# Layer 0's expert weights held in SBUF and copied per tile by ScalarE, and the second half of hT written ahead of a batch's rows, in a two-layer graph and mixture-of-experts kernel

## The chip, the core and the metric

The kernel runs on one core of one Trainium2 chip. The time is device microseconds of one execution. Its engines are TensorE (PE; PEld is its weight load), VectorE (DVE), ScalarE (ACT) and GpSimd (POOL); SyncE (SP) issues most DMAs, POOL issues the indirect ones.

## The reference, cut to what matters

The input is 8 graphs of 1024 nodes with 128 features. Two layers follow, each a graph step and then a top-2 mixture of 8 experts, all with a residual:

```
x = x + L0_gnn(layernorm(x), adj)   # h = x W + b; h' = leaky_relu(adj h, 0.2)
                                    # c = sigmoid(gate(x, h')); c x + (1 - c) h'
x = x + L0_ffn(layernorm(x))        # hidden size 256
x = x + L1_gnn(layernorm(x), adj)   # h = x W + b; a = adj h; where(a > 0, a, alpha a)
x = x + L1_ffn(layernorm(x))        # hidden size 512
# ffn: logits = x Wr + br; the two best experts e of 8, softmax weights w
#      y = sum over the two of w_e * (gelu(xn W1[e] + b1[e]) W2[e] + b2[e])
```

## The kernel before, in words

Each layer l has two stages on every engine, `graph(l)` and `experts(l)`, one after the other in each engine's own program. Nothing reorders them: each engine runs its instructions as they are written, and semaphores tie the engines together.

**Graph stage.** The loop runs over 8 batches b (one graph each). PE multiplies the adjacency (4 MB per batch, two buffers `adj0` and `adj1`, loaded by SP one batch ahead) with `h` in two halves of 8 matmul calls (`aggregate`, L708). ACT copies each half out of PSUM into `hpc` (`acc_evac`, L549, in layer 1 L551 and L552). DVE makes the activated half of `hT` from it (`hT_evac`, L1062 in layer 0, L1065 in layer 1). PE turns `hT` back into rows with the gate and router columns (`hp_rows`, L721): group 0 after the first half, groups 1 and 2 after the second. In between PE does the next batch's transposes (`t1`, L677, which waits for ACT's `ln1`, L490) and its `h_rows` (L692), which DVE moves into `h` (`h_evac`, L1053).

DVE's program of one batch b from 2 on is: the second half of hT for batch b-1, `route_2(b-2)` (weights and row numbers `idx`, L1107 to L1120), `combine(b-1)` and in layer 0 `gate(b-1)`, statistics, the first half of hT for b, the norms, `route_1(b-1)` (ending in the one-hot matrix `M`, L1098) mixed with `h_evac(b+1)`, and `rows(b-1)` (L1178, in layer 1 only, L1181 to L1183), which finishes the rows that are sent. `combine` reads what `hp_rows` wrote; in layer 0 it leads through the gate's exponential (ACT L533), the blend (ACT L540) and `ln1` (ACT L490) to the next `t1`. `ranks` on PE (L732, L734) needs `M`, and `route_2` needs `ranks`.

POOL sends the rows of each batch to their expert's region in DRAM, 16 indirect DMAs a batch (`send`, L1412), once `idx` is there (`batch_ready`).

**Expert stage.** 71 tiles of 256 rows. SP loads a tile's rows (`zrb`, a ring of 12, L431) once the tile 12 earlier has been given back; PE transposes them (L803), DVE scales them (`z_evac`, L1342), PE multiplies with W1 (`up`, L822), ACT applies gelu (L626), PE multiplies with W2 (`down`, L839), ACT adds the bias (`yt`, L634), PE transposes back (L854), DVE weighs the rows (`y_evac`, L1361, a ring of 8), and POOL gives them back with two indirect DMAs (`give_back`, L1423). PE runs `up(i)`, `turn_back(i-3)` and `down(i-2)` in one turn of its loop. POOL begins to give back when it has sent the last batch of the graph stage.

In layer 0 each tile has its own weights loaded: `load_tile_weights(i, e)` issues two DMAs of 128 KB into slot i % 8 of `w1mem` and `w2mem` (L357), in SP's program ahead of the next tile's rows, and waits for `down(i - 8)`. The first 8 are issued as the stage starts, and SP reads the tiles' experts (`owner`) itself. `zr_in` counts the rows and both weights together. From tile 31 on SP also loads layer 1's weights, from tile 47 on layer 1's first adjacency, and at tiles 59, 60, 65 and 66 the results of the first two batches (`yin`, L331), which DVE adds up beside the last tiles (`ahead`, L1020, L1022, L915 to L955) for layer 1's first norms. ACT writes layer 1's high weight parts at tiles 39 to 46 (`weight_hi`, L561) and the first `ln1` of layer 1 at tile 66.

## Time and profile before

| | us |
|---|---|
| median of 3 runs (884.55 to 889.13) | 887.02 |
| the profiled execution | 884.09 |
| its span | 882.3 |

| engine | busy us | share of the span |
|---|---|---|
| PE | 720.6 | 82% |
| DVE | 645.1 | 73% |
| POOL | 571.8 | 65% |
| ACT | 443.0 | 50% |

No engine is busy all the time, and the shares are means over four stages with different limits: layer 0's graph stage (to about 212 us on PE), its expert stage (to about 423), layer 1's graph stage (to about 613) and its expert stage (to about 850), and a short end. What a change is worth is read from the waits inside each stage. Idle gaps of 0.30 us between POOL's indirect DMAs are its own issue time and no waits.

### The profile page before, as it was taken

The numbers are of one execution on the slowest core, as the hardware profiler recorded it, in microseconds if no ns is written. First come the engines' busy times: TensorE is split into PE (matmuls) and PEld (weight loads), VectorE is DVE, ScalarE is ACT, GpSimd is POOL, SyncE is SP. The second block draws the span as 40 slices with busy tenths as digits, with TensorE's granted clock in tenths as the row PEclk, the third lists the DMA queues.
The fourth block names the chain that finished last, engine by engine and source line by source line (L and its number), as shares of the span: only waits on it lengthen the run. The fifth ranks groups of instructions, "written<-read, shape, count | busy, mean of one in ns | idle before, by whom it ended". The sixth has DMA issues, their size and how long they took to land.

```text
span 882.3 us, 16212 instructions
## 1 busy us (share of the span) xinstructions
PE 720.6 (82%) x4348; PEld 525.3 (60%) x4348; DVE 645.1 (73%) x2136; ACT 443.0 (50%) x1026; POOL 571.8 (65%) x544
## 2 busy tenths in 40 slices
PE   4898888883768799978989888883889999999940
PEld 3554444442656687856545454542679889998830
DVE  5477777788524346465688989678979889998884
ACT  2255555554425456444645545426556666666620
POOL 0006777767777777775206777767778878788871
PEclk9999999996979999998999999996999999999985
DMA  9548777652559899992598986742124454446637
GB/s 367 228 180 301 276 286 257 234 178 90 157 172 259 255 330 339 350 335 98 224 349 321 334 337 260 264 141 76 44 66 124 121 152 146 148 119 201 202 115 276
DMA packets 116038, 192.14 MB, mean 218 GB/s; under 512 B 16304, under 2 KB 78512, under 8 KB 115952
## 3 DMA queue, kind: packets, MB, share of 16 engines
q1 hardware_dynamic: 97520, 151.23, 51.0%
q0 software_dynamic: 17280, 35.69, 11.4%
q10 hardware_dynamic: 1152, 4.19, 1.2%
q8 instruction: 40, 0.66, 0.3%
q14 instruction: 46, 0.38, 0.1%
HBM read 138.82 MB, written 52.23 MB: 217 GB/s over the span
## 4 chain that ended last, share of the span: by engine, by line
POOL 32%; PE 28%; issue 12%; DVE 11%; DMA 8%; ACT 4%; SPq 4%; POOLq 0%; DVEq 0%; ACTq 0%
POOL yq L1423 22%; PE bank L708 16%; POOL zq L1412 11%; PE bank L692 3%; ACT n L490 2%; PE bank L822 2%; PE bank L677 2%; DMA zrb<-zq 2%; SPq L357 2%; PE bank L839 2%; DMA yq<-adj,zrb 2%; PE bank L721 2%; ACT dif L540 2%; DMA yin<-yq 2%; DMA yq<-dif,zrb 1%
## 5 line engine op out<-in xcount | busy, mean ns | idle before, releaser
L1412 POOL DMA_INDIRECT zq<-zrow,idx x256 | 260.1, 1016 | 201.6 <-DVE idx L1120 123.8
L708 PE MATMUL bank<-adj,h 128*128 128x512 f32 x512 | 235.5, 600 | 1.1 <-DVE h L1053 1.1
L1423 POOL DMA_INDIRECT yq<-adj,zrb x144 | 156.5, 1087 | 47.3 <-issue 41.8
L1423 POOL DMA_INDIRECT yq<-dif,zrb x140 | 155.0, 1107 | 43.9 <-issue 40.2
L708 PEld LDWEIGHTS bank<-adj,h 128*128 128x128 f32 x512 | 93.6, 194 | 90.5 <-issue 88.9
L626 ACT ACTIVATE adj<-bank,b1tab 128x256 f32<-128x256 f32 x284 | 111.7, 475 | 45.8 <-PE bank L825 38.5
L825 PE MATMUL bank<-adj,w1mem 128*128 128x256 f16 x852 | 107.3, 277 | 1.3 <-DVE adj L1344 1.3
L626 ACT ACTIVATE adj<-bank,params 128x256 f32<-128x256 f32 x142 | 59.6, 471 | 91.6 <-PE bank L822 91.4
L844 PE MATMUL bank<-adj,w2mem 128*128 128x256 f16 x852 | 104.7, 273 | 0.9 <-DVE adj L1353 0.9
L634 ACT ACTIVATE adj<-bank,params 128x256 f32<-128x256 f32 x142 | 67.4, 475 | 60.8 <-PE bank L844 43.4
L844 PEld LDWEIGHTS bank<-adj,w2mem 128*128 x852 | 83.0, 98 | 10.8 <-issue 1.5
L1353 DVE TENSOR_TENSOR adj<-adj 128x1024 f16<-128x1024 f32 x71 | 87.0, 1225 | 2.4
L825 PEld LDWEIGHTS bank<-adj,w1mem 128*128 x852 | 81.2, 99 | 11.3 <-issue 2.0
L822 PE MATMUL bank<-adj,w1mem 128*128 128x256 f32 x284 | 77.5, 397 | 9.1 <-DVE adj L1342 9.0
L1342 DVE TENSOR_SCALAR adj<-bank,params 128x256 f32<-128x256 f32 x71 | 38.5, 542 | 57.8 <-PE bank L803 57.8
L839 PE MATMUL bank<-adj,w2mem 128*128 128x256 f32 x284 | 75.4, 389 | 0.0
L721 PE MATMUL bank<-idw,hT 128*128 128x137 f32 (+1 forms) x256 | 42.9, 318 | 30.9 <-DVE hT L1065 19.2
L1361 DVE TENSOR_SCALAR dif<-bank,zrb 128x128 f32<-128x128 f32 x140 | 42.4, 344 | 25.3 <-PE bank L854 24.8
L854 PE MATMUL bank<-params,adj 128*128 128x128 f32 x284 | 55.7, 278 | 5.7 <-ACT adj L634 3.3
L822 PEld LDWEIGHTS bank<-adj,w1mem 128*128 128x128 f32 x284 | 50.7, 199 | 15.1 <-DVE adj L1342 10.7
L721 PEld LDWEIGHTS bank<-idw,hT 128*128 128x128 f32 x256 | 37.5, 217 | 36.5 <-DVE hT L1065 21.6
L1361 DVE TENSOR_SCALAR adj<-bank,zrb 128x128 f32<-128x128 f32 x144 | 43.6, 344 | 18.4 <-PE bank L854 17.8
(212 smaller groups left out, 1041.8 us busy)
## 6 DMA issues: line engine op xcount, KB each, us to landing
adj<-in_adj_dram SPq DMA_DIRECT2D x60, 1024.0 KB, 10.0
zrb<-zq SPq DMA_DIRECT2D x142, 130.0 KB
yin<-yq SPq DMA_DIRECT2D x18, 512.0 KB, 8.7
w1mem<-in_w_dram SPq DMA_DIRECT2D x71, 128.0 KB
w2mem<-in_w_dram SPq DMA_DIRECT2D x71, 128.0 KB
xs<-x SPq DMA_DIRECT2D x16, 512.0 KB, 7.9
xin<-xs SPq DMA_DIRECT2D x12, 512.0 KB, 11.0
adj<-yq SPq DMA_DIRECT2D x10, 512.0 KB, 5.2
```

Of the source, the lines that this page charges most:

```text
L626: ins = act.activation(stage[l].h32[k if l else i % 4][:, 256 * c:256 * c + 256], hid_ps[k][c // 2][:, 256 * (c % 2):256 * (c % 2) + 256], ...
L634: act.activation(stage[l].yT[i % 2], yT_ps[:, 0:TILE], ACT.Identity, bias=col(f"b2_{l}")[:, ds(e, 1)], scale=1.0 / WSCALE if l else 1.0).t ...
L708: ins = pe.matmul(acc[hf][:, :], h[j][:, t, 0:D], adjs[(b + l) % 2][:, t, 512 * hf:512 * hf + 512], start=(t == 0), stop=(t == T - 1))
L721: ins = pe.matmul(hpb[g][:, (t - a) * WX[l]:(t - a + 1) * WX[l]], hT[:, t * P:t * P + P], idx_w[l][:, :], start=True, stop=True)
L822: ins = pe.matmul(o, w1f[:, i % WRING, c * P:c * P + P], zTe[k], start=True, stop=True)
L825: ins = pe.matmul(o, w1q[:, ds(e, 1), w, c * P:c * P + P], zTe[k][:, 256 * v:256 * v + 256], start=(n == 0), stop=(n == 2))
L839: ins = pe.matmul(yT_ps[:, 0:TILE], w2f[:, i % WRING, c * P:c * P + P], stage[0].h32[i % 4][:, 256 * c:256 * c + 256], start=(c == 0), sto ...
L844: ins = pe.matmul(yT_ps[:, 0:TILE], w2q[:, ds(e, 1), w, c * P:c * P + P], h16[i % 4][:, v, 256 * c:256 * c + 256], start=(c == 0 and n == ...
L1353: tt_(o[:, 1, 0:n], buf.h32[k][:, 0:n], o[:, 0, 0:n], ALU.subtract).then_inc(y.h16, 1)
L1361: ins = V.tensor_scalar(buf.ye[i % YRING][:, s, :], y_ps[:, s * P:s * P + P], zr[i % ZRING][:, s, D + 1:D + 2], None, ALU.mult)
L1412: pool.indirect_dma_start(out=zq[l], out_offset=bass.IndirectOffsetOnAxis(ap=idx[b % 2][:, t, k:k + 1], axis=0), in_=zrow[b % 2][:, t, k, ...
L1423: pool.indirect_dma_start(out=yq[l], out_offset=bass.IndirectOffsetOnAxis(ap=zr[i % ZRING][:, s, D:D + 1].bitcast(u32), axis=0), in_=stage ...
```

## The change

Layer 0's weights for all 8 experts are loaded once, by two DMAs of 1 MB that SP issues in the graph stage behind batch 2 (`load_weights`), into `wall`, a half of the memory that was `w1mem` and `w2mem`. ACT copies one tile's 512 columns at a time from there into a ring of 4 slots in `adj0` (`copy_weights`), two tiles ahead, and PE's `up` waits for that copy and reads the slot. SP's loads per tile, its reads of `owner` and its waits for `down` go. ACT reads its tiles' experts 8 tiles ahead of before. On DVE, `hT_evac(b, 1)` moves from the start of batch b+1 to just ahead of `rows(b-1)` in batch b.

```diff
-WRING = E
+WRING = 4
...
-        wmem = [sb(f"w{i}mem", [P, E * 2 * max(HID)], f16) for i in (1, 2)]
...
+        wmem = sb("wmem", [P, E * 4 * HID[1]], f16)
+        wall = wmem[:, 0:E * 4 * HID[0]].bitcast(f32).rearrange("p (e n) -> p e n", e=E)
...
+                self.w = [piece(2048 + 2 * HID[0] * i, 2048 + 2 * HID[0] * (i + 1)) for i in range(WRING)]
...
-            def load_tile_weights(i, e):
-
-                if i >= WRING:
-                    sp.wait_ge(LY[0].yT_ps, i - WRING + 1)
-                for w, src in ((w1f, w1_0), (w2f, w2_0)):
-                    sp.dma_start(w[:, i % WRING, :], src[ds(e, 1), :, :]).then_inc(zr_in[i % ZRING], 16)
+            def load_weights():
+
+                for k, src in enumerate((w1_0, w2_0)):
+                    sp.dma_start(wall[:, :, k * HID[0]:(k + 1) * HID[0]], src.rearrange("e p n -> p e n")).then_inc(LY[0].w_in[0], 16)
...
                     if b < NB - 3:
                         load_x(l, b + 3)
+                    if l == 0 and b == 2:
+                        load_weights()
...
-                    if l == 0 and WRING <= k < NTILES:
-                        if k % 8 == 0:
-                            e = numbers(owner, k, E - 1, mybir.EngineType.SP)
-                        load_tile_weights(k, e[k % 8])
...
+                def copy_weights(i, e):
+                    if i >= WRING:
+                        act.wait_ge(y.yT_ps, i - WRING + 1)
+                    act.activation(stage[0].w[i % WRING], wall[:, ds(e, 1), :], ACT.Copy).then_inc(y.w_copied, 1)
+
+                e = numbers(owner, 0, E - 1, mybir.EngineType.Activation)
+                if l == 0:
+                    act.wait_ge(y.w_in[0], 32)
+                    copy_weights(0, e[0])
+                    copy_weights(1, e[1])
                 for i in range(NTILES):
-                    if i == EARLY:
+                    if i == EARLY - 8:
                         act.wait_ge(s_late, 3 * (l + 1))
...
                     gelu(i, e[i])
                     if i >= 2:
                         yt(i - 2, e[i - 2])
+                    if l == 0 and i + 2 < NTILES:
+                        copy_weights(i + 2, e[i + 2])
...
                     pe.wait_ge(y.zt_done, i + 1)
+                    if l == 0:
+                        pe.wait_ge(y.w_copied, i + 1)
...
                 for b in range(NB):
                     first, second = b < NB - 2, b >= 1
-                    if second:
-                        hT_evac(b - 1, 1)
                     if b >= 3:
                         write(route_2(b - 2))
...
                     write(route_1(b - 1), *([h_evac(b + 1)] if b < NB - 1 else []),
                           *([first_tables(l)] if b - 2 == EARLY_B - 1 else []))
+                    hT_evac(b, 1)
                     write(rows(b - 1))
                 last = NB - 1
-                hT_evac(last, 1)
                 write(route_2(last - 1))
```

For batches 0 and 1 the moved call lands where it stood in the order of instructions; it stands earlier in batches 2 to 7, six times in each layer.

VectorE before, layer 1, a batch of the graph stage from the end of `route_1` (`M`) to the start of `route_2` (`rt_w`); L1178 to L1183 are `rows`, L1065 is the second half of hT:

```order
L1098 TENSOR_TENSOR M<-oh 128x64
L1178 TENSOR_TENSOR zrow<-z,zrow 128x8x128
L1181 COPY zrow<-zrow 128x8x256
L1182 CAST zrow<-tid 128x16
L1183 TENSOR_SCALAR tid<-tid 128x16
L1065 SCALAR_TENSOR_TENSOR hT<-hpc,nalpha 128x512
L1107 TENSOR_SCALAR rt_w<-rt_e 128x8
```

VectorE now, the same place (line numbers are 6 higher):

```order
L1104 TENSOR_TENSOR M<-oh 128x64
L1071 SCALAR_TENSOR_TENSOR hT<-hpc,nalpha 128x512
L1184 TENSOR_TENSOR zrow<-z,zrow 128x8x128
L1187 COPY zrow<-zrow 128x8x256
L1188 CAST zrow<-tid 128x16
L1189 TENSOR_SCALAR tid<-tid 128x16
L1113 TENSOR_SCALAR rt_w<-rt_e 128x8
```

The half of hT now has one instruction of the batch ahead of it, M, where it had five; what stands from `rt_w` on has the same instructions ahead of it as before. In layer 0 the same place has L1181 to L1183 only.

ScalarE before, layer 0's expert stage, in the middle of the tiles: gelu (L626, two halves) and the bias of the tile two back (L634); the ISA rows move a register:

```order
L626 ACTIVATE adj0<-bank4,params 128x256
L634 ISA
L634 ACTIVATE adj0<-bank6,params 128x256
L626 ISA
L626 ACTIVATE adj0<-bank0,params 128x256
```

ScalarE now, the same place (gelu is L619, the bias L627, the copy L633):

```order
L619 ACTIVATE adj0<-bank4,params 128x256
L627 ISA
L627 ACTIVATE adj0<-bank6,params 128x256
L633 ISA
L633 ACTIVATE adj0<-wmem 128x512
L619 ISA
L619 ACTIVATE adj0<-bank0,params 128x256
```

One copy of 128x512 and a register move stand between the bias and the next tile's gelu.

SyncE before, layer 0's expert stage, from one tile's rows to the next's and over the store of x3:

```order
L431 DMA zrb<-zq0 128x2x130
L357 ISA
L357 DMA w1mem<-in_w1_0_dram 128x256
L357 DMA w2mem<-in_w2_0_dram 128x256
L364 DMA xs0<-x3_1 128x1024
L431 ISA
```

SyncE now:

```order
L429 DMA zrb<-zq0 128x2x130
L364 DMA xs0<-x3_1 128x1024
L429 ISA
L429 DMA zrb<-zq0 128x2x130
L429 ISA
```

The rows of the next tile are queued behind the last tile's rows alone; 142 weight loads have gone from here.

## Rows read from the trace of the kernel before

**Rows 1.** The page, the chain that ended last, by line.

```profile
POOL yq L1423 22%; PE bank L708 16%; POOL zq L1412 11%; PE bank L692 3%; ACT n L490 2%; PE bank L822 2%; PE bank L677 2%; DMA zrb<-zq 2%; SPq L357 2%; PE bank L839 2%; DMA yq<-adj,zrb 2%; PE bank L721 2%; ACT dif L540 2%; DMA yin<-yq 2%; DMA yq<-dif,zrb 1%
```

**Rows 2.** POOL's timeline, graph stages: start, duration, what, idle before and its releaser.

```profile
110.97 0.96 POOL L1412 DMA_INDIRECT zq<-zrow,idx  x1 [1.52 <-DVE idx L1120]
179.26 0.96 POOL L1412 DMA_INDIRECT zq<-zrow,idx  x1 [3.14 <-DVE idx L1120]
...
536.26 0.96 POOL L1412 DMA_INDIRECT zq<-zrow,idx  x1 [1.52 <-DVE idx L1120]
582.43 0.96 POOL L1412 DMA_INDIRECT zq<-zrow,idx  x1 [4.48 <-DVE idx L1120]
```

**Rows 3.** POOL's timeline in layer 0's expert stage, first and last.

```profile
241.67 0.96 POOL L1423 DMA_INDIRECT yq<-adj,zrb  x1 [0.31 <-issue]
...
426.47 0.95 POOL L1423 DMA_INDIRECT yq<-dif,zrb  x1 [0.30 <-issue]
```

**Rows 4.** The tile yq on POOL from 241 to 300, landing of the give-backs.

```profile
DMA to landing us min/median/max: 2.4/2.7/3.7
```

**Rows 5.** The timeline of one batch in layer 0's graph stage.

```profile
129.24 0.69 DVE L1181 COPY zrow<-zrow 128x1024 f32<-128x1024 f32 x1
130.25 0.69 DVE L1062 SCALAR_TENSOR_TENSOR hT<-hpc 128x512 f32<-128x512 f32 x1
131.00 1.43 PE L721 MATMUL bank<-idw,hT 128*128 128x137 f32 x10 [1.23 <-DVE hT L1062]
132.44 0.28 DVE L1143 TENSOR_TENSOR gl<-h,bank 128x3 f32<-128x3 f32 x3
140.26 0.66 PE L677 MATMUL bank<-params,n 128*128 128x128 f32 x4 [1.82 <-ACT n L490]
```

**Rows 6.** The timeline of one batch in layer 1's graph stage.

```profile
507.82 1.22 DVE L1178 TENSOR_TENSOR zrow<-z,zrow 128x1024 f16<-128x1024 f32 x1
510.00 0.75 DVE L1065 SCALAR_TENSOR_TENSOR hT<-hpc,nalpha 128x512 f32<-128x512 f32 x1
510.80 1.96 PE L721 MATMUL bank<-idw,hT 128*128 128x136 f32 x10 [2.45 <-DVE hT L1065]
512.56 7.37 PE L708 MATMUL bank<-adj,h 128*128 128x512 f32 x14
```

**Rows 7.** PE's timeline: the batch before that one, and layer 0's tiles.

```profile
489.32 1.43 PE L721 MATMUL bank<-idw,hT 128*128 128x136 f32 x10 [2.44 <-DVE hT L1065]
490.58 6.17 PE L708 MATMUL bank<-adj,h 128*128 128x512 f32 x14
...
408.97 1.95 PE L822 MATMUL bank<-adj,w1mem 128*128 128x256 f32 x4 [2.49 <-DVE adj L1342]
```

**Rows 8.** Windows: length, busy of PE, PEld, DVE, ACT, POOL, PEclk, DMA share, GB/s.

```profile
80.00:85.00 5.00, 4.96 (x24) 2.64 (x23) 3.19 (x15) 1.71 (x5) 3.42 (x4) 1.00 0.43 65
...
489.32:510.80 21.48, 18.98 (x81) 10.79 (x82) 19.43 (x80) 10.66 (x24) 15.68 (x16) 1.00 0.92 350
...
331.00:361.00 30.00, 28.55 (x164) 23.97 (x164) 17.54 (x43) 18.50 (x41) 22.69 (x25) 1.00 1.02 351
```

**Rows 9.** ACT's timeline in layer 0's tiles.

```profile
321.25 0.84 ACT L626 ACTIVATE adj<-bank,params 128x256 f32<-128x256 f32 x2 [0.68 <-PE bank L822]
322.26 0.47 ACT L634 ACTIVATE adj<-bank,params 128x256 f32<-128x256 f32 x1 [0.17 <-PE bank L839]
```

**Rows 10.** Groups by line, shapes: busy, mean ns.

```profile
L561 ACT ACTIVATE w2mem<-zrow 128x512 f16<-128x512 f32 x4 | 2.4, 612 | 0.0
L529 ACT ACTIVATE zrow<-z 128x1024 f16<-128x1024 f32 x8 | 8.5, 1057 | 0.3
```

**Rows 11.** The timeline at the end of layer 0's expert stage.

```profile
388.68 0.42 SPq L331 DMA_DIRECT2D yin<-yq  x1
394.23 2.48 DVE L1020 TENSOR_TENSOR xin<-xin,yin 128x1024 f32<-128x1024 f32 x2 [2.71 <-DMA yin<-yq]
397.23 2.07 PE L822 MATMUL bank<-adj,w1mem 128*128 128x256 f32 x4 [4.04 <-DVE adj L1342]
```

More of the change, by code:

```diff
@@ L117, in moe_gnn @@
         b1tab = sb("b1tab", [P, E * CH[1]])
-        wmem = [sb(f"w{i}mem", [P, E * 2 * max(HID)], f16) for i in (1, 2)]
-        w1f, w2f = (m[:, 0:E * 2 * HID[0]].bitcast(f32).rearrange("p (e n) -> p e n", e=E) for m in wmem)
-        w1q, w2q = (m[:, 0:E * 2 * HID[1]].rearrange("p (e k n) -> p e k n", e=E, k=2) for m in wmem)
+        wmem = sb("wmem", [P, E * 4 * HID[1]], f16)
+        wall = wmem[:, 0:E * 4 * HID[0]].bitcast(f32).rearrange("p (e n) -> p e n", e=E)
+        w1q, w2q = (wmem[:, :].rearrange("p (e m k n) -> p e m k n", e=E, m=2, k=2)[:, :, m, :, :] for m in range(2))
         ident16 = sb("ident16", [P, P], f16)
@@ L243, in __init__ @@
                 self.zt_ready, self.zt_done, self.hps, self.gelu = s("zt_ready"), s("zt_done"), s("hps"), s("gelu")
-                self.hhi, self.h16 = s("hhi"), s("h16")
+                self.hhi, self.h16 = (s("hhi"), s("h16")) if l else (None, None)
+                self.w_copied = None if l else s("w_copied")
                 self.yT_ps, self.yT_done, self.y_ps, self.y_done = s("yT_ps"), s("yT_done"), s("y_ps"), s("y_done")
@@ L261, in arrived @@
         def arrived(l, i):
-            return 48 * uses(0, i) if l == 0 else 48 * uses(1, i) - 32 * (i // ZRING + 1)
+            return 16 * uses(l, i)
         def sent(b):
@@ L406, in experts @@
                 sp.wait_ge(s_early, 2 * (l + 1))
-                if l == 0:
-                    e = numbers(owner, 0, E - 1, mybir.EngineType.SP)
-                    for i in range(WRING):
-                        load_tile_weights(i, e[i])
                 for j in range(2):
@@ L432, in experts @@
                         .then_inc(zr_in[i % ZRING], 16)
-                    k = i + 1
-                    if l == 0 and WRING <= k < NTILES:
-                        if k % 8 == 0:
-                            e = numbers(owner, k, E - 1, mybir.EngineType.SP)
-                        load_tile_weights(k, e[k % 8])
                     k = i - PADS_AT
@@ L635, in yt @@
                                    bias=col(f"b2_{l}")[:, ds(e, 1)], scale=1.0 / WSCALE if l else 1.0).then_inc(y.yT_done, 1)
-                e = []
+                def copy_weights(i, e):
[7 more added lines that the diff above has]
+                    copy_weights(1, e[1])
                 for i in range(NTILES):
-                    if i == EARLY:
+                    if i == EARLY - 8:
                         act.wait_ge(s_late, 3 * (l + 1))
-                    if i % 8 == 0:
-                        e += numbers(owner, i, E - 1, mybir.EngineType.Activation)
+                    if i % 8 == 0 and i + 8 < NTILES:
+                        e += numbers(owner, i + 8, E - 1, mybir.EngineType.Activation)
                     gelu(i, e[i])
@@ L821, in up @@
                         if l == 0:
-                            ins = pe.matmul(o, w1f[:, i % WRING, c * P:c * P + P], zTe[k], start=True, stop=True)
+                            ins = pe.matmul(o, stage[0].w[i % WRING][:, c * P:c * P + P], zTe[k], start=True, stop=True)
                             continue
@@ L838, in down @@
                         if l == 0:
-                            ins = pe.matmul(yT_ps[:, 0:TILE], w2f[:, i % WRING, c * P:c * P + P],
+                            ins = pe.matmul(yT_ps[:, 0:TILE], stage[0].w[i % WRING][:, HID[0] + c * P:HID[0] + c * P + P],
                                             stage[0].h32[i % 4][:, 256 * c:256 * c + 256],
@@ L1220, in graph @@
                         write(route_2(0))
+                        hT_evac(1, 1)
                         continue
@@ L1235, in graph @@
                             write(stats_1(0, 3))
+                        hT_evac(0, 1)
                         continue
```

## The prediction

> **What bounds the kernel now.** I read four views in this order. The chain of waits by line [rows 1] says where to look: POOL's two lines of indirect DMAs, giving back (L1423) and sending (L1412), hold a third of the span, PE's aggregation a sixth. The share of the weight loads (L357) is 2%. So most of what SP and the DMA engines do less after this change lies beside something.
>
> Next POOL's timeline. In both graph stages POOL starts batches late because `idx` is late: 1.52 us at 110.97 (two more batches look the same), 3.14 at 179.26, 1.52 at 536.26, 4.48 at 582.43 [rows 2], of which 0.30 each is POOL's own issue gap. From 179.26 it runs almost without a wait to the end of layer 0: it gives back from 241.67 to 426.47 [rows 3], 142 DMAs at 0.96 + 0.30 = 1.26 us, 2.53 us a tile. Layer 0's tiles are POOL's. In layer 1 the same holds from 582.43 to its last give-back near 864; what comes before 582.43 is not.
>
> Third, the timelines of one batch. In layer 0 the second half of hT starts at 130.25, behind `rows` (129.24), and PE waits 1.23 us for it (131.00). But `combine` (gl, 132.44) is DVE's work after both; gate, blend and `ln1` follow, and PE waits again, 1.82 us, for that `ln1` at 140.26 [rows 5]. In layer 1 the wait for hT is 2.45 us, from 507.82 to 510.75 DVE does `rows` and hT, and PE has no second wait behind it: its 14 matmuls run on [rows 6]. PE is the loop there, with POOL and DVE close: of 21.48 us POOL is busy 15.68 + 16 x 0.30 = 20.5, DVE 19.43 [rows 8].
>
> Fourth, the hand-over at layer 0's end, which POOL does not set: DVE waits 2.71 us for the results that SP asked for at 388.68, goes on at 394.23, and PE's tile 65 starts at 397.23 after 4.04 us idle; its clock is low there (2.07 us for four matmuls) [rows 11]. Between 331 and 361 the DMA engines are full, 1.02 [rows 8].
>
> **The sum** is made against the profiled execution, 884.09 us (span 882.3 and 1.8 around it). That is 2.9 below the median 887.02, so the forecast for the runs is the median plus the sum.
>
> *The weight loads, layer 0's tiles.* 142 DMAs of 128 KB and their issues go, 18.6 MB. POOL hides nearly all of it: 71 tiles x 2.53 us stay. What is left is the hand-over. SP issues the results of batch 1 at tile 66, for which the give-back of tile 54 must have landed. POOL ends that tile at 241.67 + 55 x 2.53 = 380.8, 0.6 later with one long DMA; a give-back lands in 2.7 us where the DMA engines are not full [rows 4], so about 384.5 in place of 388.68. The load took 5.5 us among full engines; with less traffic I take 4.5. DVE then goes on at 389 instead of 394.23: **-5.1**. Bounds: 0 (the same DMAs, the same times) and -8 (landing in 2.4, the load in 3).
>
> *The copies.* 71 on ACT. The trace has no such copy; the nearest row is a copy and scale of 512 columns from SBUF, 0.612 us, and one of 1024 takes 1.057 [rows 10]. I take 0.61, bounds 0.6 and 1.06. A tile on ACT is then 0.84 + 0.17 + 0.47 [rows 9] + 0.61 + about 0.06 of gaps = 2.15 us, just what fits before the next gelu (the wait for PE is 0.68 now), and under POOL's 2.53. Behind a copy on ACT stand the next tile's gelu, for which PE's `down` waits two tiles later, and at tile 66 `ln1`, for which DVE waits in the hand-over: one copy on that path, **+0.6**. Eight tiles also have `weight_hi` (0.6 to 0.7) and take some 3.0 on ACT, 8 x 0.5 = 4 us late in all; the cover is PE's lead over POOL, which the ring of 12 allows and which the lighter DMA load lets PE keep. Without that cover POOL would wait up to 4 us, and PE's end of the stage come as much later. At the start two copies (1.3 us) stand before the first gelu; POOL gives back 27 us later, so 0.
>
> *The one load.* 2 MB behind x of batch 5. At the 351 GB/s that full engines moved some 6 us of all of them. The DMA share is 0.43 from 80 to 85 [rows 8], when one batch's loads are through and the next adjacency has just been asked for: the load fills that hole, 0; bound +1.
>
> *hT in layer 1.* Six times hT goes ahead of `rows`, 2.2 us. PE's loop gets that much shorter, until POOL or DVE holds it. POOL's end can gain only its waits after the first moved batch: 1.22 before 536.26 and 4.18 before 582.43, **-5.4**. The batch at 513 has none. Then POOL is continuous to its end. Bounds -6.6 and -2 (DVE has only 1 to 2 us of idle a batch).
>
> *hT in layer 0.* Six times `rows` is 1.0 us. On DVE the swap changes nothing for `gl`: the same instructions stand ahead of it. PE gets hT 1.0 us earlier and then waits 1.0 longer for `ln1`: 2.83 in place of 1.82, in four batches (those with a moved hT and a next `t1`). Price on the path by itself: 0. But this longer wait has a price of its own in the clock. After waits of 2.44 to 2.49 PE's clock fell in some cases and not in others: at 489.32 it kept the high clock (10 matmuls 1.43, then 14 in 6.17), at 510.80 not (1.96 and 7.37, so 1.73 us more), nor at 408.97 (1.95 for four) [rows 6, 7]. Of five waits of this length in layer 1 three ended low; after waits of 1.82 none did. In layer 0 the matmuls behind `ln1` are the loop (`t1`, aggregation, `h_rows`, `h_evac`, `route_1`, `idx`), so a fall counts in full, and POOL waits for `idx` in each of these batches. I take 2.5 falls of four: 2.5 x 1.75 = **+4.4**, bounds 0 and +7.
>
> The Trainium skill (TensorE: Matmul & The Clock Gate, Part 1) says the array's clock has two states, 1.2 and 2.4 GHz, set by how busy PE has been lately, so that hiding one wait and lengthening another is not neutral. By that rule the sum is the one above; without it, it would be 4.4 less, which is the first rival. Rows 6 and 7 agree with it: 1.96 against 1.43 us.
>
> Sum: -5.1 + 0.6 - 5.4 + 4.4 = **-5.5 us**: 878.6 in a profiled execution, 881.5 for the median.
>
> **The rivals.**
>
> *No fall of the clock in layer 0.* For: the wait of 2.83 stands alone among long matmul runs, while those of layer 1 have a short `ranks` and 0.9 us of idle ahead. Against: its length is above all that ended low. Then -9.9: 877.1.
>
> *The hand-over gains nothing.* DVE may be held by something else at tile 63 to 66, by ACT's added copies or by the results' landing, which depends on POOL's give-backs more than on the weights. For: POOL, not the loads, times SP's step 66. Against: 388.68 is 4 us later than POOL alone explains. Then -5.4 + 4.4 + 0.6 = -0.4: 886.6.
>
> *Slower: the clock in layer 0.* The price of a fall was read where other work stood beside it. Here the whole stretch from `t1` to `h_rows`, some 8 us from 117.9 to 126.1, is PE's alone. If PE stays low for most of it, a batch costs up to 8 us; at 5 us in four batches +20, so -9.9 + 20 = +10: 897. It decides for slower from (9.9 + 4.4) / 4 = 3.6 us per batch. For: four equal batches in a row. Against: each fall seen cost 1.7 to 1.9.
>
> *ACT becomes the pace of layer 0's tiles*, if a copy takes much more than 1.0 us: above 2.53 us a tile each 0.1 costs up to 7 us, less what the lead hides. At 1.06 it is 2.6 and +1 to +5: 884 to 886 with the rest as above.
>
> **How the numbers follow.** Forecast 0.45, its own range 877.5 to 885. No fall 0.22. No gain in the hand-over or ACT's pace 0.22. Slower by the clock 0.11. A change under 0.5%, 4.4 us, is about what a measurement of this kernel can't tell from none. Faster is the rival without falls and most of the forecast (0.33): 0.55. The same is the rest of the forecast and nearly all of the third: 0.33. Slower: 0.12. The range, 871 to 890, holds both bounds of the hand-over and of the falls, and leaves out the far clock case.
>
> **What would show it.** POOL's give-backs in layer 0 stay at 1.26 us each, DMA share in the tiles falls from about 1.0 to near 0.7. ACT's copies take about 0.61. DVE's first addition of batch 1's results starts about 5 us earlier, measured from POOL's first give-back. PE's wait for hT in layer 1 falls from 2.45 to under 1, and POOL's wait before layer 1's sixth batch goes. In layer 0 the waits for `ln1` grow to about 2.8, and some are followed by matmuls at the low clock. The forecast is wrong if POOL's pace changes with the DMA load, if its waits in layer 1 stay, or if a fall costs far more than 1.75 us.

## The result, and the profile after

Measured side by side, five runs each: 885.88 us before (884.39 to 889.13), **878.13 us after** (876.44 to 880.53), ratio 0.9921 with a 95% interval of 0.9892 to 0.9949. The profiled execution went from 884.09 to 880.53, its span from 882.3 to 878.7. The forecast of 881.5 has the right sign and the time is 3.4 us below it. The medians gained 7.8 us, where the sum has 5.5. Inside the profiled pair the span moved by 3.6 only: the execution profiled after is the slowest of its five, and the one profiled before is faster than all five timed beside it, so the pair shows half of the gain, and some 4 us of it stand in no trace. Two of the four terms had other sizes than I gave them.

The quickest way to see where 3.6 us come from is to follow POOL. These are rows of its timeline after the change: start, duration, what, idle before and its releaser.

```profile
88.58 0.96 POOL L1418 DMA_INDIRECT zq<-zrow,idx  x1 [4.33 <-DVE idx L1126]
112.25 0.96 POOL L1418 DMA_INDIRECT zq<-zrow,idx  x1 [3.29 <-DVE idx L1126]
185.16 0.95 POOL L1418 DMA_INDIRECT zq<-zrow,idx  x1 [4.79 <-DVE idx L1126]
...
247.85 0.96 POOL L1429 DMA_INDIRECT yq<-adj,zrb  x1 [0.31 <-issue]
...
473.22 0.96 POOL L1418 DMA_INDIRECT zq<-zrow,idx  x1 [42.18 <-DVE idx L1126]
...
646.24 0.95 POOL L1429 DMA_INDIRECT yq<-adj,zrb  x1 [0.30 <-issue]
```

Layer 0's graph stage **lost**: POOL waits 3.29 us where it waited 1.52, 4.79 where it waited 3.14 [rows 2], and its first give-back comes at 247.85 in place of 241.67 [rows 3], 6.2 us late. The two stretches behind it gained: from that give-back to the first send of layer 1 it is 225.4 us in place of 226.2, from there to the first give-back of layer 1 173.0 in place of 180.6 (467.90 and 648.46 before).

PE's timeline after the change says why layer 0 lost, and why layer 1 gained:

```profile
119.22 1.12 PE L681 MATMUL bank<-params,n 128*128 128x128 f32 x4 [2.72 <-ACT n L483]
120.13 3.05 PE L712 MATMUL bank<-adj,h 128*128 128x512 f32 x4
...
508.47 0.70 PE L696 MATMUL bank<-wtx,n1T 128*128 128x136 f32 x4 [1.11 <-DVE h L1059]
513.67 1.43 PE L725 MATMUL bank<-idw,hT 128*128 128x136 f32 x10 [0.75 <-DVE hT L1071]
```

In layer 0 PE waits 2.72 us for `ln1` (1.82 before), and then four matmuls take 1.12 us where they took 0.66 [rows 5], the four behind them 3.05 where they took 1.88. The granted clock in these 1.12 us is 0.50, TensorE's lower level, 1.2 GHz; in the 0.66 of before it is 1.00. I call this a fall of the clock. All four batches with a moved hT and a next `t1` look like this (95.54, 119.22, 143.03, 166.84). In layer 1 the wait for hT went from 2.45 to 0.75 [rows 6], and the matmuls behind it take 1.43 us in the five batches from 492.51 to 576.71; only the last batch's, at 594.76, take 2.64. But a new wait of 1.11 us for DVE's `h` stands ahead of it, and a batch of PE's loop went only from the 21.48 us of before (489.32 to 510.80) to 21.16 (492.51 to 513.67). The window of one batch shows why (length, busy of PE, PEld, DVE, ACT and POOL, granted clock, DMA share, GB/s): of 21.18 us DVE is busy 19.55, and POOL 16.37 + 16 x 0.30 = 21.2, which is all of it.

```profile
507.82:529.00 21.18, 19.22 (x81) 10.71 (x81) 19.55 (x81) 10.74 (x25) 16.37 (x16) 1.00 0.95 360
```

From the second batch's first send of layer 1 to the first give-back POOL no longer waits for `idx` at all. Here is that stretch, before and then after (length, POOL's busy time, granted clock, DMA share, GB/s):

```profile
491.62:648.46 156.84, 115.77 (x112) 0.91 0.55 196
```

```profile
496.98:646.24 149.26, 113.80 (x113) 0.93 0.58 207
```

It is 7.6 us shorter. 1.22 + 4.18 = 5.4 of them are the two waits for `idx` [rows 2, less 0.30 each], and 2.0 are the durations of POOL's own DMAs.

The end of layer 0's expert stage, SP, DVE and PE:

```profile
389.40 0.35 SPq L333 DMA_DIRECT2D yin<-yq  x1
392.36 0.46 SPq L333 DMA_DIRECT2D yin<-yq  x1
397.06 2.49 DVE L1026 TENSOR_TENSOR xin<-xin,yin 128x1024 f32<-128x1024 f32 x2 [2.03 <-DMA yin<-yq]
400.06 2.08 PE L828 MATMUL bank<-adj 128*128 128x256 f32 x4 [3.26 <-DVE adj L1348]
412.64 2.07 PE L828 MATMUL bank<-adj 128*128 128x256 f32 x4 [3.01 <-DVE adj L1348]
429.44 7.99 PE L712 MATMUL bank<-adj,h 128*128 128x512 f32 x18 [0.53 <-DVE h L1059]
```

Measured from POOL's first give-back, DVE's addition of batch 1's results comes after 149.2 us in place of 152.6 [rows 3, 11]. Layer 1's first aggregation comes after 181.6 in place of 184.2 (it stood at 425.82). Both of PE's waits in the hand-over still end in the low clock.

### The profile page after: what moved, and what is told of

It reads as the page before. It is cut to its first block, busy times and chain, and to the rows that moved or that the text cites. A ratio compares the mean times of both kernels' runs of the same rounds, so it can differ in the third digit from the quotient of the medians.

```text
span 878.7 us, 15993 instructions
## 1 busy us (share of the span) xinstructions
PE 723.9 (82%) x4348; PEld 526.9 (60%) x4348; DVE 645.8 (73%) x2136; ACT 478.2 (54%) x1097; POOL 565.8 (64%) x544
## 3 DMA queue, kind: packets, MB, share of 16 engines
q10 hardware_dynamic: 1152, 4.19, 1.2%
## 4 chain that ended last, share of the span: by engine, by line
POOL 28%; PE 27%; DVE 18%; issue 11%; ACT 8%; DMA 7%; SPq 1%; POOLq 0%; DVEq 0%; ACTq 0%
POOL yq L1429 23%; PE bank L712 13%; POOL zq L1418 5%; PE bank L828 3%; PE bank L696 3%; PE bank L845 2%; ACT dif L533 2%; ACT n L483 2%; DMA zrb<-zq 2%; DMA yq<-adj,zrb 2%; PE bank L681 2%; DMA yq<-dif,zrb 2%; ACT z L483 1%; PE bank L725 1%; DVE st L1048 1%
## 5 line engine op out<-in xcount | busy, mean ns | idle before, releaser
L1418 POOL DMA_INDIRECT zq<-zrow,idx x256 | 256.0, 1000 | 206.0 <-DVE idx L1126 128.1
L712 PE MATMUL bank<-adj,h 128*128 128x512 f32 x512 | 239.0, 607 | 1.1 <-DVE h L1059 1.1
L619 ACT ACTIVATE adj<-bank,b1tab 128x256 f32<-128x256 f32 x284 | 111.6, 474 | 45.6 <-PE bank L831 38.8
L831 PE MATMUL bank<-adj,wmem 128*128 128x256 f16 x852 | 107.4, 277 | 1.3 <-DVE adj L1350 1.3
L850 PE MATMUL bank<-adj,wmem 128*128 128x256 f16 x852 | 105.6, 274 | 0.9 <-DVE adj L1359 0.9
L627 ACT ACTIVATE adj<-bank,params 128x256 f32<-128x256 f32 x142 | 67.3, 474 | 59.4 <-PE bank L850 42.7
L850 PEld LDWEIGHTS bank<-adj,wmem 128*128 x852 | 83.5, 98 | 11.2 <-issue 1.6
L619 ACT ACTIVATE adj<-bank,params 128x256 f32<-128x256 f32 x142 | 59.5, 470 | 55.5 <-PE bank L828 55.2
L831 PEld LDWEIGHTS bank<-adj,wmem 128*128 x852 | 81.3, 99 | 11.6 <-issue 2.1
L828 PE MATMUL bank<-adj 128*128 128x256 f32 x284 | 78.8, 402 | 7.7 <-DVE adj L1348 7.7
L845 PE MATMUL bank<-adj 128*128 128x256 f32 x284 | 75.3, 389 | 0.0
L828 PEld LDWEIGHTS bank<-adj 128*128 128x128 f32 x284 | 51.8, 203 | 13.7 <-DVE adj L1348 9.1
L483 ACT ACTIVATE n<-xin,ln_m,ln_r 128x128 f32<-128x128 f32 x128 | 50.9, 482 | 9.8 <-DVE std L960 6.5
L845 PEld LDWEIGHTS bank<-adj 128*128 128x128 f32 x284 | 50.1, 196 | 4.1
```

Of the source, the lines that this page charges most:

```text
L483: ins = act.activation(dst[:, t, :], src[:, t, :], ACT.Identity, bias=ln_m[:, i, t:t + 1], scale=ln_r[:, i, t:t + 1])
L619: ins = act.activation(stage[l].h32[k if l else i % 4][:, 256 * c:256 * c + 256], hid_ps[k][c // 2][:, 256 * (c % 2):256 * (c % 2) + 256], ...
L627: act.activation(stage[l].yT[i % 2], yT_ps[:, 0:TILE], ACT.Identity, bias=col(f"b2_{l}")[:, ds(e, 1)], scale=1.0 / WSCALE if l else 1.0).t ...
L712: ins = pe.matmul(acc[hf][:, :], h[j][:, t, 0:D], adjs[(b + l) % 2][:, t, 512 * hf:512 * hf + 512], start=(t == 0), stop=(t == T - 1))
L828: ins = pe.matmul(o, stage[0].w[i % WRING][:, c * P:c * P + P], zTe[k], start=True, stop=True)
L831: ins = pe.matmul(o, w1q[:, ds(e, 1), w, c * P:c * P + P], zTe[k][:, 256 * v:256 * v + 256], start=(n == 0), stop=(n == 2))
```

## Where my terms stood, before any experiment

The theory to test (A): the move of hT costs layer 0 its 6 us **by the clock**, since the price of the wait alone is hidden; the hand-over gains because 16 MB of traffic are gone; layer 1 gains because a wait is. Its rivals: the 2 MB load of all weights, beside the graph stage, costs layer 0 the 6 us (B); the order of DVE's work costs them, not the clock; the hand-over gains by the order of the queues. All runs below were timed in turn with the kernel before, and ratios are against it. They stand in three rounds, in which the kernel before had medians of 886.37 (experiments 1 and 2), 884.30 (traffic, results_early and experiment 4) and 886.02 us (traffic2 and experiment 5): between rounds the ratio says more than the median. Each trace is one execution, and not always a typical one: that of weights_only is the fastest of its ten (877.75, median 881.46), that of traffic the slowest of its nine (883.98, median 878.30).

## Experiment 1: the two halves of the change

**hT_only** is the kernel before with the move of hT and nothing else.

```
-                    if second:
-                        hT_evac(b - 1, 1)
...
+                    hT_evac(b, 1)
                     write(rows(b - 1))
                 last = NB - 1
-                hT_evac(last, 1)
```

> The kernel before with the second half of hT ahead of the rows in both layers, and nothing else. Theory A (the clock): in layer 0 the longer wait for ln1 lets TensorE's clock fall in four batches, 1.5 us each, and POOL's first give-back of layer 0 comes 6 us later than in the kernel before (241.7), while layer 1's waits for idx go (-6). Both together about -0.5 us: ratio 0.997 to 1.002. Theory B (the 2 MB load of the weights or its place beside the graph stage costs the 6 us of layer 0): here POOL's give-backs start at 241 to 242 as before, and the whole gains about 6 us, ratio 0.993.

Measured: 883.69 us, ratio 0.997 (0.9945 to 0.9995). **weights_only** is the changed kernel with that line put back behind `rows`.

> The change without the move of hT in either layer: resident weights and copies alone. Theory A: layer 0's graph stage is that of the kernel before (POOL's fifth batch sends from 179 to 180, first give-back at 241 to 242), the hand-over gains 2 to 3 us, and layer 1 nothing: ratio 0.996 to 0.998 against the kernel before. Theory B: the fifth batch sends from about 185 and the first give-back is near 247.8 as in the changed kernel, so the whole is 3 us slower than before, ratio 1.003 or more.

Measured: 881.46 us, ratio 0.9961 (0.9936 to 0.9986). The two ratios multiply to 0.993; the whole change has 0.992. POOL's row of the fifth batch decides between A and B. First the kernel with hT alone, then the one with the weights alone:

```profile
183.53 0.96 POOL L1412 DMA_INDIRECT zq<-zrow,idx  x1 [4.78 <-DVE idx L1120]
```

```profile
177.15 0.96 POOL L1418 DMA_INDIRECT zq<-zrow,idx  x1 [3.14 <-DVE idx L1126]
```

Their first batches started alike, at 86.73 and 86.64. So hT costs 6.3 us up to there, and the load of the weights, in the second kernel, nothing: B has fallen. From the first batch's start to the first give-back it is 153.0 us before and 153.0 with the weights alone, 159.7 with hT alone and 159.3 with both.

## Experiment 2: layer 0 without the move, and with it but a working PE

**hT_layer1** keeps the whole change, but hT moves only in layer 1.

```
+                    if l == 1:
                         hT_evac(b, 1)
                     write(rows(b - 1))
+                    if l == 0:
+                        hT_evac(b, 1)
```

> The changed kernel with hT ahead of the rows in layer 1 alone; layer 0 has the order of the kernel before. Theory A: four falls of the clock go, layer 0 ends 6 us earlier than in the changed kernel, 872 us, ratio 0.985 against the kernel before, and no matmul of the aggregation behind ln1 in layer 0 stands at the low clock. Theory B: as the changed kernel, 878, ratio 0.992.

Measured: **872.80 us** (872.38 to 874.94), ratio 0.9865 (0.9836 to 0.9894). This takes the cost away with its cause, but leaves open whether the cause is the order or the clock. **filled2** keeps the move in both layers and gives PE work ahead of its wait for `ln1` (`norm[0]`), which goes behind that for `t1_done`:

```
-                pe.wait_ge(y.norm[0], n + 1)
                 if n + hf >= 1:
                     pe.wait_ge(y.t1_done, 2 * n + hf)
+                if l == 0 and hf == 0 and 4 <= n < NB:
+                    for _ in range(FILL):
+                        pe.matmul(trb[0][:, 0:P], tri16[:, :], ones16[:, :], start=True, stop=True)
+                pe.wait_ge(y.norm[0], n + 1)
```

> The changed kernel, its order kept, with 32 short matmuls of constants (128x128) ahead of t1 of the batches 4 to 7 in layer 0, written to the bank that t1 overwrites, so that TensorE works through most of its wait for ln1. Theory A (it is the clock and not the wait): the four matmuls of t1 behind the wait take about 0.66 us in place of 1.12, two of the aggregation 1.9 in place of 3.1 for three, and layer 0 ends 4 to 6 us earlier than in the changed kernel: 872 to 874 us. If the loss is in the order of DVE's or ACT's work, this changes nothing or costs up to 1 us a batch: 878 to 882.

Measured: **872.76 us**, ratio 0.9846 (0.9815 to 0.9877), and PE's timeline reads:

```profile
115.49 1.95 PE L682 MATMUL bank<-ones,tri 128*128 128x128 f16 x32
118.48 0.66 PE L685 MATMUL bank<-params,n 128*128 128x128 f32 x4 [1.04 <-ACT n L484]
118.97 1.88 PE L716 MATMUL bank<-adj,h 128*128 128x512 f32 x4
```

The same order on DVE, the same `ln1` to wait for; 32 matmuls that compute nothing anyone reads, and t1 is back at 0.66 and the aggregation at 1.88. From the first batch's start to the first give-back it is 153.2 us. The wait that is left is 1.04 us. The 6 us of layer 0 are the clock, and all of them.

The Trainium skill (TensorE: Matmul & The Clock Gate, Part 1) puts the two states down to how busy PE has been lately. The rows agree: in the two kernels with the wait of 2.6 to 2.7 us unfilled, eight of eight batches went on at the low clock; in the ten kernels with the old order in layer 0, whose wait was 1.7 to 1.8, none of forty did, and with filling none of four.

The length of one wait is not all, though. In layer 0's sixth batch the kernel before waits twice, with 0.4 us of short matmuls in between, and goes on low after 1.12 us:

```profile
175.45 0.21 PE L732 MATMUL bank<-M,tri 128*128 128x72 f16 x1 [1.57 <-DVE M L1098]
175.49 0.35 PE L734 MATMUL bank<-M,ones 128*128 128x64 f16 x8
176.96 2.61 PE L721 MATMUL bank<-idw,hT 128*128 128x137 f32 x10 [1.12 <-DVE hT L1062]
```

The same pair of waits ended low in five of the ten kernels with the old order there. In the three with the moved hT the second wait is 0.21 and the ten matmuls take 1.43.

## Experiment 3: what the hand-over gains, and from what

Three kernels on hT_layer1. In **traffic** each tile has its two loads of 128 KB back, into a buffer that nothing reads; the copies stay.

```
+                        if k >= 10:
+                            sp.wait_ge(more_in[k % 2], 32 * ((k - 8) // 2))
+                        for n, src in enumerate((w1_0, w2_0)):
+                            sp.dma_start(stage[0].w_more[k % 4][:, n * HID[0]:(n + 1) * HID[0]], src[ds(e[k % 8], 1), :, :])\
+                                .then_inc(more_in[k % 2], 16)
```

> The kernel with hT ahead of the rows in layer 1 alone (872.8 us, DVE's addition of batch 1's results 148.7 us after POOL's first give-back of layer 0), and per tile from the eighth on the two loads of 128 KB as in the kernel before, into a buffer that nothing reads; the copies stay. Theory A (the hand-over gains because the DMA engines carry 16 MB less): DMA share in layer 0's tiles goes back above 0.9, the addition comes 152 to 153 us after the first give-back, and the whole is 3 to 4 us slower than its parent, 876 to 877. Theory B (the hand-over gains by the order of the queues or by chance): interval 148 to 149.5, whole 872 to 874.

Measured: 878.30 us, ratio 0.9933 (0.9906 to 0.996), and, in its slowest execution, the addition 157.0 us after the first give-back, later than either theory had it. The waits of SP's queue show one that the edit brought in, that for its own added loads:

```profile
SPq L440 <- DMA adj<-in_w_dram: 14.1, 19, 2.2
```

This is the line waited at, total us, times, and the longest. The kernel before has no such wait. **traffic2** has four semaphores for the ring of four, and no wait at that line any more.

> The kernel of the first traffic run again, its two loads of 128 KB a tile now in a ring of four with a semaphore for each, so that SP waits for a load of four tiles ago (the ring of two made SP wait 14 us for its own loads, 19 times). The parent stays the kernel with hT ahead in layer 1 alone: the addition of batch 1's results 148.7 us after the first give-back, 872.8 us. Theory A (16 MB of traffic time the hand-over): addition at 152 to 153, the whole 876 to 877. Theory C (traffic does nothing once SP isn't held): 148 to 149.5, and 872 to 874.

Measured: 876.92 us, ratio 0.9906 (0.9879 to 0.9934), addition 152.6 us after the first give-back. The windows from 331 to 361, of traffic2 and then of its parent (length, busy of PE, PEld, DVE, ACT and POOL, granted clock, DMA share, GB/s):

```profile
331.00:361.00 30.00, 27.47 (x157) 22.70 (x156) 16.06 (x40) 22.49 (x50) 22.85 (x24) 1.00 1.01 342
```

```profile
331.00:361.00 30.00, 27.60 (x163) 23.67 (x163) 16.16 (x39) 23.47 (x52) 22.98 (x24) 1.00 0.78 246
```

Theory A has what it forecast: POOL does the same (22.9 us busy), the DMA engines are full again, and the addition is back at its old place. The loads are worth 3.9 us in the addition; the ratios differ by 0.0041, 3.6 us, and their intervals just overlap. What moved is SP's request for the second half of the results, 146.6 us after the first give-back against 142.6; from there to the addition it is 6.0 in both. Here are the rows of tile 66 (`zrb`) and the request (`yin`), of traffic2 and then of its parent:

```profile
384.81 0.38 SPq L431 DMA_DIRECT2D zrb<-zq  x1
385.38 0.81 SPq L440 DMA_DIRECT2D adj<-in_w_dram  x2
386.24 0.42 SPq L335 DMA_DIRECT2D yin<-yq  x1
```

```profile
385.12 0.37 SPq L429 DMA_DIRECT2D zrb<-zq  x1
385.55 0.46 SPq L333 DMA_DIRECT2D yin<-yq  x1
```

From the rows to the request it is 1.43 us against 0.43: 1.0 of the 3.9 us is the issue of two loads that stand ahead of the request in SP's program, and no traffic. For the other 2.9 traffic2 doesn't separate the two, as it puts back the bytes and SP's instructions together; no run moved the bytes alone. That full engines have a part in it is argued from the kernel before, where a give-back landed in 2.7 us between 241 and 300, in 4.1 between 300 and 340 and in 6.7 between 370 and 386. (To layer 1's first send it is 228.0 us from the first give-back against 220.3, since three falls of the clock behind the later addition came on top in this profile.)

**results_early** has SP ask for batch 1's results at tiles 63 and 64.

```
-                        if i in (NEXT_X + 6, NEXT_X + 7):
+                        if i in (NEXT_X + 4, NEXT_X + 5):
```

> The same parent (872.8 us), where SP asks for the results of batch 1 at tiles 63 and 64 in place of 65 and 66. Theory A (the hand-over is set by that load): SP asks 5 us earlier, DVE's addition comes 4 to 5 us earlier (144 us after the first give-back), and layer 1's graph stage starts 3 to 5 us earlier: 868 to 870. Rival (DVE's own work, or ACT's tiles, stand behind the load): the addition comes earlier but PE's first aggregation of layer 1 by less than 1 us, 872 to 873.

Measured: 871.22 us, ratio 0.9865 (0.983 to 0.99), the ratio of its parent. SP asks 140.2 us after the first give-back in place of 142.6 (381.16 less 240.96, and 385.55 less 242.92), DVE no longer waits for the results at all, yet its addition comes after 147.4 us, 1.3 earlier and not the 4 to 5 of theory A, and PE's wait at tile 65 shrinks from 3.03 to 1.16:

```profile
391.35 1.13 PE L828 MATMUL bank<-adj 128*128 128x256 f32 x4 [1.16 <-DVE adj L1351]
```

But layer 1's first aggregation comes 175.4 us after the first give-back, where hT_layer1 has 176.7, and POOL's first send of layer 1 220.2 us after it, where hT_layer1 has 220.3. The wait that is gone stands again one batch later, and longer, 2.48 us of PE for DVE's `h` (1.23 in hT_layer1):

```profile
454.83 0.70 PE L696 MATMUL bank<-wtx,n1T 128*128 128x136 f32 x4 [2.48 <-DVE h L1059]
457.76 4.50 PE L712 MATMUL bank<-adj,h 128*128 128x512 f32 x6
```

The second row is a fall of the clock. It follows the longer wait, in this kernel and in both_filled below (2.38 us), and not in the two with a wait of 1.23 and 1.37 there (hT_layer1, weights_only): the same six matmuls take 2.82 us in hT_layer1, and the next group of `hp_rows` starts about 1 us later than there, counted from the first give-back. My theory has fallen here and the rival holds, though the first aggregation gained 1.3 us where the rival had less than 1: behind the load stands DVE's own work. In the five kernels with at most one fall at tiles 65 and 69 and no second copy (hT_layer1, results_early, both_filled, weights_only, no_copies) the distance to the first send is 220.1 to 220.7 us, a floor that an earlier load doesn't move.

PE's clock goes with much of the rest of the spread, though no run filled these waits to show it. Ordered by how many of PE's two waits at tiles 65 and 69 ended in the low clock (about 2.08 us for the four matmuls, where 1.13 is the high clock), the time from first give-back to first aggregation of layer 1, in the kernels without the loads, is: none, 176.7, 175.4 and 175.4 (hT_layer1, results_early, both_filled below); one, 177.0, 177.9 and 180.8 (weights_only, no_copies, copies_twice); two, 181.6, 181.8 and 181.1 (the changed kernel, filled2, filled_l1 below). Waits of 3.0 us ended at either clock, and in copies_twice one of 3.53 ended high.

## Experiment 4: the price of the copies

**no_copies**, on hT_layer1:

```
-                    if l == 0 and i + 2 < NTILES:
+                    if l == 0 and i + 2 < WRING:
                         copy_weights(i + 2, e[i + 2])
...
-                        pe.wait_ge(y.w_copied, i + 1)
+                        pe.wait_ge(y.w_copied, min(i + 1, WRING))
```

> The same parent (872.8 us), where ScalarE copies the weights of the first four tiles only and TensorE uses these four copies for all tiles, so that the tiles from the fifth on are computed with other experts' weights: the price of 67 copies. Theory A (POOL paces the tiles, one copy lies on the hand-over): 0 to 1 us less, 872 to 873. Rival (ACT's queue delays gelu and ln1 in the hand-over by several tiles' worth): PE's waits for DVE's zT at tiles 65 and 69 shrink by over 1.5 us and the whole is 868 to 870.

Measured: 871.00 us, ratio 0.9853 (0.9818 to 0.9887), against 872.80 and 0.9865 with them. The ratios can't be told apart; they differ by 1.1 us and the medians by 1.8. **copies_twice** adds a second copy ahead of each:

```
+                    act.activation(stage[0].w_more[i % WRING], wall[:, ds(e, 1), :], ACT.Copy)
                     act.activation(stage[0].w[i % WRING], wall[:, ds(e, 1), :], ACT.Copy).then_inc(y.w_copied, 1)
```

> The same parent (872.8 us) with each copy made twice, the second into a buffer that nothing reads. ACT's tile goes from 2.15 to 2.77 us, above POOL's 2.53, so that ACT should pace layer 0's tiles once PE's lead is used up: 71 x 0.24 = 17 us less a lead of up to 15. Theory A: POOL's last give-back of layer 0 comes 2 to 15 us later, 875 to 888 us. If ACT has more room than my sum of its tile says: 873 to 875.

Measured: 872.62 us, ratio 0.9854 (0.9817 to 0.989): no difference that can be told. In the trace the second copy does reach the hand-over: layer 1's first send comes 222.9 us after the first give-back, where the parent has 220.3, and POOL's own shorter DMAs later on hide it. ACT's timeline, one tile and the start of the next:

```profile
299.95 0.47 ACT L628 ACTIVATE adj<-bank,params 128x256 f32<-128x256 f32 x1
300.32 0.62 ACT L634 ACTIVATE adj<-wmem 128x512 f32 x1
300.84 0.62 ACT L635 ACTIVATE adj<-wmem 128x512 f32 x1
302.21 0.84 ACT L620 ACTIVATE adj<-bank,params 128x256 f32<-128x256 f32 x2 [0.75 <-PE bank L830]
```

A copy takes 0.62 us, but the next instruction starts 0.52 behind its start. The Trainium skill (ScalarE: Activation LUTs, What ACT_TABLE_LOAD costs) says that back-to-back activations overlap by about 93 ns; the 0.10 here agrees. My sum for the tile added the durations. By starts it is 0.84 + 0.17 + 0.37 + 0.52 = 1.90 us with one copy, not 2.15, and 2.42 with two, still under POOL's 2.53; ACT even waits 0.75 for PE in these rows.

## Experiment 5: how much of layer 1's gain is the clock

In layer 1 the order of before had waits of 2.44 us, and behind some of them the low clock. **filled_l1** is weights_only with filling there, so that hT comes as late as it did and the clock holds.

```
+                    if l == 1 and g == 1:
+                        for _ in range(FILL):
+                            pe.matmul(hpb[1][:, 0:P], tri16[:, :], ones16[:, :], start=True, stop=True)
                     pe.wait_ge(y.hT_ready, 2 * n + (1 if g == 0 else 2))
```

> The kernel with the resident weights and the old order of hT in both layers (881.5 us), with 32 short matmuls of constants in layer 1 ahead of PE's wait for the second half of hT, so that the wait stays and TensorE's clock holds. Theory A (the gain of hT in layer 1 is the shorter wait): falls of the clock cost 3 x 1.7 us in PE's chain, but the waits for hT remain; POOL's first send to its first give-back of layer 1 goes from 182.5 to 177 to 179 us, where the move of hT gives 173 to 174.5: 876 to 879. Theory D (most of the gain of that move is the clock): 173 to 175 us, and 872 to 874 in all. If the clock doesn't matter there: 181 to 182.5 us and 880 to 882.

Measured: 875.79 us, ratio 0.9891 (0.9862 to 0.9919), against 881.46 for its parent. From the first send to the first give-back of layer 1 it is 178.0 us. Its parent has 182.5, the kernel before 180.6, and the kernels with the moved hT 173.2, 174.6 and 173.3 (hT_only, hT_layer1, filled2). Of the 8 to 9 us between weights_only and the new order the filling thus gives back 4.5, and by the ratios 6.2 of 8.5, each good to some 3 us.

POOL's rows say what the rest is, and it is hardly the shorter wait. From the second batch's send on, weights_only waits 1.23 + 1.23 + 4.19 = 6.65 us for `idx` (over the 0.30 of POOL's own), filled_l1 1.22, the kernels with the moved hT nothing. So the clock is 5.4 of these 6.65 us and the order of hT by itself 1.2. Against the 5.4 stand 0.9 us that the filling itself costs: it is also put ahead of a wait of 0.53 (the second batch's), which is shorter than its own 1.95, and the second batch's first send comes 24.8 us after the first in place of 23.9. The remaining 2 to 4 us up to the 173 to 175 of the new order are that 0.9 and POOL's own DMAs: its 112 sends of that stretch are busy 116.6 us in filled_l1, 116.3 in weights_only, 115.7 before, and 113.7 to 115.2 in the ten kernels with the moved hT. Why they differ is open. One batch of filled_l1 on PE's timeline: the wait is filled but for 0.64 us, and the 14 matmuls behind it take 6.17, as in every later batch of this kernel:

```profile
504.39 1.95 PE L724 MATMUL bank<-ones,tri 128*128 128x128 f16 x32
506.98 1.43 PE L729 MATMUL bank<-idw,hT 128*128 128x136 f32 x10 [0.64 <-DVE hT L1075]
508.24 6.17 PE L713 MATMUL bank<-adj,h 128*128 128x512 f32 x14
```

**both_filled** is results_early with the same filling ahead of the first and the last wait for hT in layer 1.

> The kernel with hT ahead in layer 1 alone and the results of batch 1 asked for two tiles earlier (871.2 us), with the same 32 short matmuls in layer 1 ahead of the two waits for hT that are still about 2 us (the first batch's and the last's). In the profile of its parent the aggregation behind the first wait was 1.7 us longer than in the kernel before. Theory A: it stays at the high clock in every execution, up to 1.7 us less: 869 to 870.5. If the clock holds there anyway, or POOL and DVE hide it: 871 to 872.

Measured: 872.37 us, ratio 0.9837 (0.9806 to 0.9867), where its parent had 871.22 and 0.9865: no difference that can be told. The sentence in the expectation on its parent's profile was a misreading: that parent's 18 matmuls behind the first wait took 7.89 us, the high clock, so there was no fall to save there. The parent's fall stands one batch later (the 4.50 us at 457.76), behind waits that are not filled, and both_filled has it too (4.34 at 459.32). The changed kernel, hT_only, traffic and traffic2 had a fall behind the first wait (9.4 to 9.6 us in place of 7.89), behind the same wait of 1.96 as in the others.

## The prediction, step by step

- **hT in layer 0** (+4.4: 2.5 falls of four at 1.75). Mechanism right, and shown by filled2; the size off. It was four falls of four at about 1.5 (a batch took 23.8 us in place of 22.3, 112.25 to 136.07), with the last batch 5.9 in sum, and 6.2 at the first give-back. I took the odds from waits of 2.44 in layer 1, where the falls were three of five, though this wait is longer than all of those. The rival without falls had 0.22 and is out; the one with 5 us a fall too.
- **The hand-over** (-5.1, +0.6 for a copy). This term was too large. The step that missed is SP's request: 144.5 us after the first give-back in place of 147.0, where I had 142.8. POOL ended tile 54 1.4 us later than before (140.5 for 139.1), and of the delay that I put down to full engines a part is SP's own issue of the weight loads, as the rows of traffic2 show. From the request to the addition it is 4.7 us in place of 5.5 (I had 4.5). (My working also adds up to 384.1 and -5.2, not 384.5 and -5.1.) The addition gained 3.4 us in the changed kernel (3.9 on hT_layer1) and PE's first aggregation 2.6, in place of 4.5. That the loads set it is shown by traffic2, bytes and issues together. Behind the wait for the results stands DVE's own work, as results_early shows, and both clock falls stayed. hT_layer1, in whose trace neither fall happened, has 7.5 us less than before to the first aggregation (176.7 in place of 184.2) and 6.0 to the first send of layer 1 (220.3 in place of 226.2), falls of before included.
- **The copies.** 0.62 us against 0.61 forecast. On the path 0 to 1.8 us. ACT's tile was summed 0.25 too long, which cost nothing as POOL's 2.53 hid it. POOL's give-backs stayed at 1.26 us, as forecast.
- **The one load**, 0: hT_only and weights_only show it.
- **hT in layer 1** (-5.4, bounds -6.6 and -2). The size is right, and for another reason than I gave, which is luck. POOL's two waits went, 1.22 and 4.18, 5.4 us; first send to first give-back went down by 7.5, outside the bounds, and the 2 us on top are POOL's own DMAs. But I had the waits go because PE's loop would get up to 2.2 us shorter. A batch without a fall got 0.3 us shorter (21.48 to 21.16), as DVE's `h` and POOL stood right behind. What went with the wait for hT were the falls behind it, at 510.80, 555.45 and 580.14 (a batch with the first took 23.16 us). filled_l1 shows this against weights_only, where the clock is 5.4 of 6.65 us; for the kernel before it is read from the same rows and not run. I had priced falls for the longer wait of layer 0 and not for the shorter one of layer 1. They don't come on top of POOL's waits either: a wait of the engine that paces the stage holds the falls ahead of it already.
- **Not in the sum**: a fall in layer 1's first batch, +1.7 (7.89 and then 9.59 us for 18 matmuls), in four of the eleven profiles with an unfilled wait of 1.96 us there; what decides it is open. And POOL's give-backs of layer 1, first to last, 213.0 us in place of 215.4. Of 142 there, 67 before and 63 after take over 1.1 us, most of them 1.4 to 1.6, where the others take 0.96; in layer 0 three and six do. Over all kernels this stretch varied by 2.4 us with no relation to the edits, so I count it as noise. Why layer 1 has these long ones is open.

Sum in the trace: +6.2 (layer 0's graph), -2.6 (to layer 1's first aggregation), +1.7 (its first batch), -7.5 (to the first give-back), -2.4 (give-backs), +1.0 (the tail) = -3.6 us, the span's difference. Against the sum of -5.5 the terms missed by +1.8 (hT in layer 0) and +1.9 (hand-over), POOL's own DMAs gave -2.1 in the stretch of hT in layer 1, and +0.3 was not in it (+1.7 - 2.4 + 1.0): the total came close because the misses had both signs. POOL's own DMAs, which no term has and no run explains, give 4.5 us (2.1 and 2.4), more than the 3.6 in all; and of the 7.8 us that the medians gained, more than half is in no trace. The sign of the forecast rests on its mechanism; its closeness is luck in good part.

The better kernel is the change without hT's move in layer 0: 872.8 us, some 5 below the changed kernel, and at a ratio of 0.9865 to the one before, in its own round 13.6 us. Asking for the results earlier (871.2) can't be told from it, and in the trace it gains nothing.

## What to carry to other kernels

Price a wait of TensorE by its length before and after the edit, and by the waits close to it, not by whether the path hides it: where an edit makes one grow past what ended low elsewhere in the same trace, count the low clock behind it in every repeat, and where an edit shortens one, count the falls that vanish, but once: where the pacing engine's wait is already in the sum, they are inside it. Test it with a few matmuls that nobody reads, in a bank that the next matmul overwrites: it separates the clock from the order in one run, if the filling is shorter than the wait. And sum an engine's tile by the starts of its instructions, not by their durations.

## What was not expected of the hardware

- A wait of 0.9 us more, itself hidden, cost 1.5 us a batch, in eight batches of eight. Ahead of layer 0's `t1` waits of 1.7 to 1.8 never ended low (0 of 40), those of 2.63 to 2.72 always did. In layer 1 waits of 1.96 to 2.56 and in the tiles those of 2.5 to 3.5 did in some cases and not in others, and a pair of 1.57 and 1.12 did in five of ten: the length of the wait alone doesn't decide it.
- 16 MB less of loads did not change POOL's indirect DMAs (22.9 us busy of 30 at a DMA share of 1.01 and of 0.78); what moved was SP's next request, by 4.0 us; from there to the addition it took 6.0 us in both kernels.
- A ring of two for loads that nothing reads made SP wait 19 times, 14.1 us in all, and the addition of the results came 4.4 us later than with the ring of four (157.0 and 152.6), in the slowest of nine executions; the ratios differ by 0.0027.
